# A graph network's norm stage, rearranged from passes over all tiles into a pipeline of three engines

**Profile.** How to read it: one execution, slowest core, us unless ns; L and a number is a source line. 1 busy time by engine, 2 the same in 40 slices (tenths; PEclk the granted TensorE clock), 3 DMA queues, 4 the chain that set the end, 5 groups by cost and what they waited for, 6 DMA issues and landing times. The chain is left out here.

```text
span 2087.3 us, 37718 instructions
## 1 busy us (share of the span) xinstructions
PE 1448.9 (69%) x6734; PEld 830.2 (40%) x6746; DVE 1408.7 (67%) x4166; ACT 640.5 (31%) x1402; POOL 1072.5 (51%) x1066
## 2 busy tenths in 40 slices
PE   1882556666666736888439888607888887888896
PEld 0331334333333425666326555403434433343453
DVE  4886545454545326999988989977556666565487
ACT  1761445444454421220126555400000000000243
POOL 3002577777777760000018888607777777777000
PEclk9995788888888875665559999957878889887898
DMA  5522788888888538999126776523333333334101
GB/s 118 143 80 67 248 313 283 300 292 297 293 292 291 219 112 299 331 313 323 47 70 209 212 221 212 165 86 114 104 105 105 104 106 104 105 105 96 24 26 37
DMA packets 248939, 363.83 MB, mean 174 GB/s; under 512 B 62423, under 2 KB 192240, under 8 KB 248804
## 3 DMA queue, kind: packets, MB, share of 16 engines
q0 software_dynamic: 53248, 156.99, 22.1%
q1 hardware_dynamic: 145330, 128.38, 20.2%
q10 hardware_dynamic: 50226, 76.90, 12.5%
HBM read 243.85 MB, written 124.89 MB: 177 GB/s over the span
## 5 line engine op out<-in xcount | busy, mean ns | idle before, releaser
L1190 POOL DMA_INDIRECT rows<-exchange_row,exchange_idx x416 | 426.0, 1024 | 162.9 <-issue 119.2
L1882 POOL DMA_INDIRECT neighbours_nbr<-h_rows,src_of x416 | 395.1, 950 | 179.1 <-issue 69.2
L1692 POOL TENSOR_TENSOR attend_msg<-attend_val,scores_or_h 128x512 f32<-128x512 f32 x208 | 213.6, 1060 | 348.6 <-DMA attend_val<-rows 336.8
L1919 PE MATMUL neighbours_nb_ps<-neighbours_nbr,neighbours_oh 128*128 128x272 f32 x832 | 303.5, 481 | 93.1 <-DMA neighbours_nbr<-h_rows,src_of 42.7
L1099 ACT ACTIVATE exchange_row<-exchange_psV 128x512 f32<-128x512 f32 x416 | 223.5, 604 | 304.0 <-DMA rows<-exchange_row,exchange_idx 160.4
L1175 PE MATMUL exchange_psV<-tab,exchange_hot 128*128 x1248 | 310.1, 371 | 0.0
L1971 DVE TENSOR_TENSOR acc<-acc,neighbours_nb_ps 128x272 f32 x416 | 179.1, 431 | 174.7 <-PE neighbours_nb_ps L1919 173.8
L1738 PE MATMUL attend_att_ps<-attend_msg,attend_oh 128*128 128x272 f32 x832 | 222.4, 417 | 46.9 <-DVE acc L1771 28.8
L1919 PEld LDWEIGHTS neighbours_nb_ps<-neighbours_nbr,neighbours_oh 128*128 128x128 f32 x832 | 153.8, 213 | 224.9 <-DVE neighbours_nbr L1957 172.1
L1456 PE MATMUL scores_psQ<-tab,scores_hot 128*128 x1248 | 176.8, 278 | 65.5 <-DVE scores_hot L1466 36.6
L1172 PE MATMUL exchange_psV<-parts,exchange_A6T 111*128 111x256 bf16 x416 | 128.7, 309 | 95.5 <-ACT exchange_row L1099 93.7
(11 more groups left out here) (316 smaller groups left out, 1979.2 us busy)
## 6 DMA issues: line engine op xcount, KB each, us to landing
attend_val<-rows SPq DMA_DIRECT2D x416, 128.0 KB
scores_kq<-rows ACTq DMA_DIRECT2D x208, 128.0 KB, 4.6
scores_kq<-rows SPq DMA_DIRECT2D x208, 128.0 KB, 3.6
scores_hot<-slotT SPq DMA_DIRECT2D x26, 512.0 KB
scores_or_h<-loT ACTq DMA_DIRECT2D x22, 512.0 KB
scores_or_h<-keyT ACTq DMA_DIRECT2D x22, 512.0 KB, 6.2
exchange_hot<-loD ACTq DMA_DIRECT2D x22, 512.0 KB, 5.9
exchange_rec_in<-planes SPq DMA_DIRECT2D x416, 2.0 KB
```

The lines of the kernel that those rows point to most:

```text
L1190: pool.indirect_dma_start(out=s.rows, out_offset=bass.IndirectOffsetOnAxis(ap=idx[:, j // G % 4, j % G:j % G + 1], axis=0), in_=row[:, j % ...
L1692: pool.tensor_tensor(msg[:, half, q:q + 2, 0:DIM].rearrange("p g (h d) -> p g h d", h=H), val[:, group, q:q + 2, :].rearrange("p g (h d) - ...
L1882: pool.indirect_dma_start(out=nbr[j % TWO][:, 0:DIM], out_offset=None, in_=s.h_dram, in_offset=bass.IndirectOffsetOnAxis(ap=s.src_of[:, j: ...
L1919: pe.matmul(ps[q % 4][:, 0:LW], oh[:, half, q, :], nbr[half * G + q][:, :], start=True, stop=True).then_inc(summed, 1)
```

**Old kernel.**

| what | value |
|---|---|
| time, median of 3 runs | 2083.64 us (2082.47 to 2088.14) |
| profiled execution, its time | 2089.05 us |
| profiled execution, its span | 2087.3 us |
| busy over the span: PE, DVE, ACT, POOL | 69%, 67%, 31%, 51% |
| stretch 1347 to 1408 us (the norm stage): busy PE, DVE, ACT, POOL | 0.00, 49.42, 2.02, 7.12 us |
| same stretch: granted TensorE clock | 0.50 from 1354 us on |

**Computes.**

```python
def _layernorm(x, axis=-1, eps=1e-05):
    m = jnp.mean(x, axis=axis, keepdims=True)
    v = jnp.var(x, axis=axis, keepdims=True)
    return (x - m) / jnp.sqrt(v + eps)
...
    # L0: ex / (den[s] + EPS), msg = v[t] * attn, summed over the edges of a node
    out = jax.ops.segment_sum(msg, s, num_segments=n)
...
    x = _layernorm(x + _L0_gnn_ref(x, edge_index, edge_attr_18, ...), axis=-1)
    x = _layernorm(x + _L1_gnn_ref(x, L1_gnn_relvectors, ..., src, dst, edge_type_16), axis=-1)
    return x
```

**Patch.** The norm is done tile by tile. VectorE weighs tile t, GpSimd adds x to it, and VectorE takes the moments of tile t - 3 and the aggregate of tile t - 4. For each five tiles ScalarE takes the root, VectorE makes the reciprocal and the shift (minus mean times reciprocal), and ScalarE does the last step as an activation with scale and bias. A store goes out for each five tiles; the last tile's 53 rows have a store of their own behind the fifth. The addition of the two partial sums and the reciprocals of the denominators are as they were.

```diff
-    BATCH = 6
+    BATCH = 5
     CUT = 14
+    BEHIND = 3
...
             def _(pool):
                 pool.tensor_tensor(s.acc[0][:, CUT:, :], s.acc[0][:, CUT:, :], s.acc[1][:, CUT:, :], ALU.add).then_inc(others, 1)
+                pool.wait_ge(x_in, 32)
+                for t in range(NT):
+                    pool.wait_ge(weighed, t + 1)
+                    pool.tensor_tensor(s.h[:, t, :], s.h[:, t, :], x[:, t, :], ALU.add).then_inc(with_x, 1)
...
             def _(act):
-                act.wait_ge(step, 6)
-                act.activation(std[:, :], mv[:, :, 1], ACT.Sqrt, bias=s.eps[:, 0:1]).then_inc(rooted, 1)
+                for k in range(NT // BATCH):
+                    tiles = slice(k * BATCH, (k + 1) * BATCH)
+                    act.wait_ge(mv_made, (k + 1) * BATCH)
+                    act.activation(std[:, tiles], mv[:, tiles, 1], ACT.Sqrt, bias=s.eps[:, 0:1]).then_inc(rooted, 1)
+                    act.wait_ge(scaled, 2 * k + 2)
+                    for t in range(k * BATCH, (k + 1) * BATCH):
+                        act.activation(s.h[:, t, :], s.h[:, t, :], ACT.Identity, bias=shift[:, t:t + 1],
+                                       scale=rstd[:, t:t + 1]).then_inc(normed, 1)
...
+                def weigh(t):
+                    dve.tensor_tensor(s.h[:, t, :].rearrange("p (h d) -> p h d", h=H),
+                                      s.acc[0][:, t, 0:DIM].rearrange("p (h d) -> p h d", h=H),
+                                      rden[:, t, :, None].to_broadcast([P, H, DIM // H]), ALU.mult).then_inc(weighed, 1)
+
+                def moments(t):
+                    dve.wait_ge(with_x, t + 1)
+                    dve.bn_stats(stats[:, t, :], s.h[:, t, :]).then_inc(stats_made, 1)
+
+                def gather(t):
+                    dve.wait_ge(stats_made, t + 1)
+                    dve.bn_aggr(mv[:, t, :], stats[:, t, :]).then_inc(mv_made, 1)
+
+                def scale(k):
+                    tiles = slice(k * BATCH, (k + 1) * BATCH)
+                    dve.wait_ge(rooted, k + 1)
+                    dve.reciprocal(rstd[:, tiles], std[:, tiles]).then_inc(scaled, 1)
+                    dve.wait_ge(scaled, 2 * k + 1)
+                    dve.scalar_tensor_tensor(out=shift[:, tiles], in0=mv[:, tiles, 0], scalar=-1.0, in1=rstd[:, tiles],
+                                             op0=ALU.mult, op1=ALU.mult).then_inc(scaled, 1)
...
+                for t in range(NT + BEHIND + 1):
+                    if t < NT:
+                        weigh(t)
+                    if 0 <= t - BEHIND < NT:
+                        moments(t - BEHIND)
+                    if t - BEHIND >= 1:
+                        gather(t - BEHIND - 1)
+                    if t - BEHIND - 1 >= BATCH and (t - BEHIND - 1) % BATCH == 1:
+                        scale((t - BEHIND - 1) // BATCH - 1)
+                scale(NT // BATCH - 1)
```

More of the change, by code:

```diff
@@ L1787, in stage_norm @@
         rstd = sb("rstd", [P, NT], F32)
-        others = sem("others")
-        x_in, step, normed, rooted, stored = sem("x_in"), sem("step"), sem("normed"), sem("rooted"), sem("stored")
+        shift = sb("shift", [P, NT], F32)
+        blank, others, x_in, step, weighed, with_x, stats_made, mv_made, rooted, scaled, normed, stored = (sem(n) for n in (
+            "blank", "others", "x_in", "step", "weighed", "with_x", "stats_made", "mv_made", "rooted", "scaled", "normed", "stored"))
         full = NT - 1
@@ L1793, in _ @@
             def _(sp):
-                sp.wait_ge(step, 1)
+                sp.wait_ge(blank, 1)
                 sp.dma_start(x[:, 0:full, :], io["x"][0:full * P, :].rearrange("(t p) f -> p t f", p=P)).then_inc(x_in, 16)
                 sp.dma_start(x[0:LAST, full, :], io["x"][full * P:N, :]).then_inc(x_in, 16)
-                for t in range(0, full, BATCH):
+                for t in range(0, NT, BATCH):
+                    end = min(t + BATCH, full)
                     sp.wait_ge(normed, t + BATCH)
-                    sp.dma_start(s.h_dram[t * P:(t + BATCH) * P, :].rearrange("(t p) f -> p t f", p=P),
-                                 s.h[:, t:t + BATCH, :]).then_inc(stored, 16)
-                sp.wait_ge(normed, NT)
+                    sp.dma_start(s.h_dram[t * P:end * P, :].rearrange("(t p) f -> p t f", p=P),
+                                 s.h[:, t:end, :]).then_inc(stored, 16)
                 sp.dma_start(s.h_dram[full * P:N, :], s.h[0:LAST, full, :]).then_inc(stored, 16)
-                sp.wait_ge(stored, 16 * (full // BATCH + 1))
+                sp.wait_ge(stored, 16 * (NT // BATCH + 1))
             @block.gpsimd
@@ L1814, in _ @@
             @block.vector
             def _(dve):
[L1816 to L1824, removed]
-                dve.wait_ge(others, 1)
-                link(dve.tensor_scalar(den[:, :, :], s.acc[0][:, :, DIM:UW], EPS_SOFTMAX, None, ALU.add))
@@ new lines, in _ @@
+                dve.memset(x[:, full, :], 0.0).then_inc(blank, 1)
+                dve.tensor_tensor(s.acc[0][:, 0:CUT, :], s.acc[0][:, 0:CUT, :], s.acc[1][:, 0:CUT, :], ALU.add).then_inc(step, 1)
+                dve.wait_ge(step, 1)
+                dve.wait_ge(others, 1)
+                dve.tensor_scalar(den[:, :, :], s.acc[0][:, :, DIM:UW], EPS_SOFTMAX, None, ALU.add).then_inc(step, 1)
+                dve.wait_ge(step, 2)
+                dve.reciprocal(rden[:, :, :], den[:, :, :]).then_inc(step, 1)
@@ new lines, in _ @@
+                dve.wait_ge(step, 3)
+                for t in range(NT + BEHIND + 1):
[8 more added lines that the diff above has]
+                scale(NT // BATCH - 1)
```

**Forecast.** The norm stage, alone between two barriers, passes its losses to the whole kernel. Last steps ending 7.8 us earlier (2 us of it from the moments) plus 2 us from stores made about 10 us: 2074.0 us, range 2068.0 to 2080.0.

**Outcome.** About level: a run takes 0.36% less time than it did.

The changed kernel takes 2076.99 us (median of 7 runs, 2074.01 to 2081.44) against 2084.05 us for the kernel before (2082.38 to 2090.71): a ratio of 0.9964, 95% interval 0.9947 to 0.9981. That is 7 us faster by the medians, and 0.36% by the ratio.

A forecast was written before the change was run, and what follows sets the result against it.

The forecast's parts named there:

- GpSimd and VectorE do not run two-operand work in SBUF at once: Norm stage: two-operand additions in SBUF seem not to overlap, so full overlap of GpSimd's addition with VectorE was not counted on.
- a tile takes 0.95 us and the moments end 2 us earlier: Norm stage: weighing 0.34, GpSimd's addition 0.55, handover 0.06 us a tile; moments end at 1387.3 instead of 1389.1.
- 3.0 us pass from the last moments to the end of the last step: Norm stage's end: root, reciprocal and shift 0.9 us, five ScalarE steps at 0.42 us; end at 1390.3 instead of 1398.06.
- the stores end 2 us sooner: Behind the last step: last stores carry 0.58 MB in 1.7 us, where the old ones took 4 us; 2 us off.
- The feared table loads: No-gain case, thought unlikely: bn_stats shut out, dearer handovers, a table load per ScalarE batch; 2086 us; slower had chance 0.04.

**Why the prediction was right, and where its terms were off.**

The time was forecast 10 us lower, at 2074 us with a range of 2068 to 2080, and measured 7 us lower at 2076.99. Direction and range held; "faster by over 0.3%" held by little, since the interval reaches from 0.19% to 0.53%. The main cause of the gain: the norm stage, alone between two barriers, became 6.46 us shorter (44.98 to 38.52 us from the first weighing to the next stage's first work). Of this, 4.10 us come from the last steps, which run on ScalarE behind the moments and leave only five tiles after the last aggregate, 1.65 us from the stores that go out earlier, and 0.71 us from the moments. It takes both moves, but each alone is worth nearly as much: with the addition put back on VectorE the stage still gained 4.89 us (the kernel took 2079.73 us), with the last step put back on VectorE 4.81 us (2078.81 us). By the working of the forecast the stage should have lost 9.8 us, rounded to 10; its mechanism held, and three of its terms were too large.

- **That GpSimd and VectorE do not run two-operand work in SBUF at once: right.** Behind GpSimd's 0.72 us addition a weighing took 0.74 us and ended 0.28 us after it; its mean rose from 419 to 657 ns. With the reciprocals moved to PSUM, so that one of the two operands is no longer in SBUF, the weighing took 391 ns beside the same additions, the stage fell by a further 6.2 us (38.52 to 32.30) and the kernel took 2073.49 us, 0.9944 (0.9924 to 0.9964) of the kernel before. The same shows where the partial sums are added: VectorE's 3808 columns took 10.18 us, of which 3.99 came after GpSimd's 6.48 us were over. All 3808 need about that long by themselves, an estimate of 4.1 us: in the kernel before, 256 columns took 419 ns (the weighing) and 512 took 682 (a product in the scores stage), 1.03 ns for each more. The Trainium skill, "GPSIMD Engine Reference", section "1. Specifications", says that GpSimd shares its SBUF interfaces with VectorE and contends with instructions of two SBUF inputs; the trace agrees, and bn_stats, with one input, stayed at 412 ns beside it (409 before).
- **That a tile takes 0.95 us and the moments end 2 us earlier: the size was off, 0.71 us.** There are two rhythms, not one. While GpSimd has a weighed tile waiting, a tile takes 0.85 us, better than forecast. Once VectorE has put in its first reciprocal and shift, two small steps of 0.15 and 0.17 us, GpSimd has none waiting, and a tile takes 1.08 us: 0.28 for the weighing, 0.72 for the addition (forecast at 0.55) and 0.08 until GpSimd starts. The mean of the two, 0.98 us (24.55 for 25 additions), comes near the forecast's 0.95 by chance: neither rhythm is the forecast one. That the small steps start the second rhythm is inferred from the runs together; to leave out them alone was not tried. The lead did not return in the 14 tiles that were left, since weighing and addition then take turns one for one; with the reciprocals in PSUM, where neither keeps the other out, GpSimd waited 0.43 us behind a set of small steps and then ran five additions without a gap. Together with the small steps' own time the loss was 3.8 us: with one root for all tiles, no small steps in between and the last step on VectorE, the stretch from the first weighing to the last aggregate took 22.60 us, against 26.36 in the changed kernel and 26.35 with the steps in and ScalarE's last step cut to one column. With the moments eight tiles behind instead of three the slower rhythm came five tiles later and the additions took 1.16 us less, but 3.2 us more of moments followed the last of them, 28.41 us in all.
- **That 3.0 us pass from the last moments to the end of the last step: 4.86 us.** The five ScalarE steps took 2.56 us, 0.51 apart, where the forecast had 0.42, the length of a copy of the same size (one step lasts 0.59 us, and each overlaps the next). And the last root could not begin when its aggregates were done, at 1381.44, but only at 1383.00, because ScalarE was at the five tiles before until about then (1380.53 + 2.56). That wait of 1.56 us is most of what the term lacked; with ScalarE's step cut to one column it was 0.50 us. The Trainium skill, "ScalarE: Activation LUTs", section "Rules for kernel authors", budgets about 0.3 us an activation (with the bias from a column) and 0.83 ns an element; an estimate from that is 0.51 us for 256 columns, which is the pace measured, not the 0.59 us that one lasts.
- **That the stores end 2 us sooner: 1.65 us.** The last store's data now moves for about 2 us, until 1389 us (DMA share 0.78 in the microsecond before, 0.06 in the one behind), but 4.6 us from the end of that to the next stage's copy at 1393.60 were not touched by the change. Nor does the smaller last store shorten it by itself: with stores by five but the last step on VectorE, 8.67 us passed from the last step to that copy, against 8.95 before and 7.30 in the changed kernel, since the stores ahead of the last were still moving (DMA share 1.00 from 1388 to 1389 us there, with the last step over at 1386.10). ScalarE's steps, five tiles at a time, let them land first.
- **The feared table loads did not come.** Roots and last steps alternate on ScalarE five times, and the timeline shows one table load (1.28 us), at the stage's start as before.

The sum of 9.8 us was thus too large by 1.1 us in the moments, by 1.9 in the last step and by 0.35 in the stores, which leaves the 6.46 us of the stage.

**What to carry to other kernels.**

Before work is moved from VectorE to GpSimd, look whether the VectorE work that should run beside it reads two operands in SBUF: here such a pair took turns, and putting one small operand into PSUM shortened the stage by nearly as much again as the whole change (6.2 after 6.46 us; the kernel's median fell by 3.5 us more). In a pipeline in which two engines take turns, a few small instructions on one of them can use up the lead for good, so read the period late in the stage as well as at its start. And price the moves of a change one at a time and together: two that gain 4.9 and 4.8 us alone gained 6.5 together.

**What was not expected of the hardware.**

The lead of the weighing over the addition never came back once lost: 1.08 us a tile for the last 14 tiles against 0.85 before them. From the two rhythms, an estimate: the addition keeps VectorE's weighing out for about 0.57 us (0.85 less 0.28), and the rest of its 0.72 us, 0.15, is a start that can pass while VectorE weighs, if GpSimd's tile is ready; no run shows the two parts of an addition separately. Also, ScalarE's step with scale and bias from columns took 0.51 us for 256 columns (2.56 for five in a row) and 0.30 us for one column (1.50 for five), so more than half of it does not depend on the size.
